# Another order for the opening of a fused adapter and feed-forward kernel, with one split on GpSimd and one residual added by TensorE

## The chip, the core and the metric

The kernel runs on one NeuronCore of a Trainium2 chip. The metric is the device time of one execution in microseconds (us). Five engines work side by side, each through its own instructions in order: TensorE (PE in the rows; its weight loads are PEld), VectorE (DVE), ScalarE (ACT), GpSimd (POOL) and SyncE (SP), which here only issues transfers. They meet through semaphores: an instruction counts one up when it ends, another engine waits until the count is reached.

## What is computed

Two blocks follow each other on x of 2 batches, 2048 tokens and 512 features, all in float32:

```python
# block 0: adapter, one expert of 16 per batch
hidden = gelu(x @ down_W.T + down_b)                     # 512 -> 128
hidden = hidden @ Wsel.T + bsel + domain_emb[idx]        # 128 -> 128, Wsel chosen by the batch's id
x1 = layernorm(hidden @ up_W.T + up_b + x) * ln_gamma + ln_beta      # 128 -> 512
# block 1: feed-forward, one expert of 8 per batch
h = gelu(x1 @ Wi_b + bi_b)                               # 512 -> 2048
y = layernorm(h @ Wo_b + bo_b + x1) * gamma_b + beta_b   # 2048 -> 512
```

Where the id of a batch is out of range, block 0 uses `hidden` itself in place of the expert's output.

## The kernel before

**Split products.** TensorE works on operands of type `fp32r`. Each float32 operand is split into a rounded half (a copy to `fp32r`, mostly on ScalarE) and the remainder (source minus rounded half, on VectorE or GpSimd). A product is then three passes, rounded by rounded, rounded by remainder, remainder by rounded; the helper `three` issues them (lines 830 to 832). Nearly everything that TensorE reads thus has one instruction on ScalarE and one subtraction elsewhere in front of it.

**Tiles.** Eight tiles of 512 tokens, four per batch, each of four sub-tiles of 128 tokens. The feed-forward part runs in 16 chunks of 128 hidden features: `up_layer` makes a chunk of h, `down_layer` adds its product with Wo to `acc`. The adapter for the next tile is spread over the chunks of the present one.

**The fold.** Since nothing nonlinear stands between the expert and `up_W`, the kernel multiplies them once for each batch: `fold_product(b)` makes `fold_w[b]` from `exp_w` and `up_w`, in bank `ps_h[b]`. ScalarE takes its rounded half (`fold_round`, line 436) and VectorE its remainder (`fold_rest`, line 602). The biases are folded in the same way (`bias_product`), and `up_b` goes to all partitions by a product of ones with a row that is zero but for its first partition (line 952); VectorE copies the outcome to `up_b_raw` (line 720, semaphore `up_b_wide`), and GpSimd then adds it to the rows of x (`add_raw_bias`, line 347).

**The opening.** Tile 0 has no tile before it, so its adapter is a sequence of its own, written out by hand for each engine; there is no planner, and what stands in the code is the order on each engine. TensorE first runs identity products (`keep_warm`, numbers in `WARM`), then `first_down(0)` to `first_down(3)` (x times down_W in four parts; part j needs the remainder of x, `first_rest(j)`), `fold_product(0)`, and for each sub-tile s the adapter's product into `acc[:, s]`. VectorE adds the rows of x (`adapter_sum`, line 632), takes the statistics (lines 735 to 742), centers (746) and scales (753); GpSimd takes the inverse root (317). TensorE transposes the outcome (`turn(s)`, line 931), ScalarE rounds it (`x1t_round`, 440) and VectorE takes its remainder (`x1t_rest`, 652). As soon as sub-tiles 0 and 1 are there, the first four chunks are begun on half the tokens (`first_early(1)`, `early_products(c, 1)`), and finished when sub-tiles 2 and 3 have come. From there on the ordinary loop over chunks follows.

**Transfers.** SP issues nearly all of them in one order; ScalarE issues `down_W` and the first two parts of x transposed. What lands is waited for by a semaphore for each piece.

Of the kernel before, what the change touches and what calls it, by code (L numbers as in the profile page):

```python
# [21 lines left out]
ALU = mybir.AluOpType  # L22
# [5 lines left out]
P = 128  # L28
# [16 lines left out]
UP_AT, NORM_AT, TURN_AT, SPLIT_AT = (4, 6, 8, 10), (5, 7, 9, 11), (6, 8, 10, 12), (7, 9, 11, 13)  # L45
WARM = (4, 3, 4)
EARLY = 4
# [3 lines left out]
def adapter_ffn(nc, xT_d, x_d, ids_d, down_d, upW_d, exp_d, vec0_d, w_d, bi_d, vec1_d, out_d):  # L51
    with ExitStack() as ctx:
# [36 lines left out]
        one_row = rows[:, 1, 2, :]  # L89
        up_b_raw = rows[:, 1, 3, :]  # L90
        valid = sb("valid", [P, 3, BATCH])
        ids = sb("ids", [1, 4, BATCH], I32)
# [47 lines left out]
        down_landed, up_landed, up_b_landed = sem("down_landed"), sem("up_landed"), sem("up_b_landed")  # L140
        up_b_spread, up_b_wide, bias_copied = sem("up_b_spread"), sem("up_b_wide"), sem("bias_copied")
        exp_landed = [sem(f"exp_landed{b}") for b in range(BATCH)]
        vec0_landed = sem("vec0_landed")
# [55 lines left out]
        def _(sp):  # L199
            sp.dma_start(ids[:, 0:2, :], ids_d.rearrange("p (i b) -> p i b", b=BATCH)).then_inc(ids_landed, 16)  # L200
            sp.dma_start(up_raw, upW_d).then_inc(up_landed, 16)
            sp.wait_ge(const_ready, 4)
            sp.dma_start(one_row[0:1, :], vec0_d[:, 0, :]).then_inc(up_b_landed, 16)
            sp.wait_ge(idx_ready, 1)
# [10 lines left out]

            load_exp(0)
            first_xt(2)
            first_rows(0)
            load_exp(1)
            first_xt(3)  # L220
            first_rows(1)
            sp.dma_start(vec0[:, :, :], vec0_d[:, 1:3, :].to_broadcast([P, 2, D])).then_inc(vec0_landed, 16)
            first_rows(2)
# [22 lines left out]
            sp.wait_ge(up_b_wide, 1)  # L246
            sp.wait_ge(up_b_ready, 2)
            for s in range(SUB):
                sp.wait_ge(xb_ready, s + 1)
                sp.dma_start(rows[:, 1, s, :], x_d[1, s, :, :]).then_inc(rows_landed[s], 16)  # L250
# [43 lines left out]
        def _(pool):  # L294
# [61 lines left out]
            add_raw_bias(1)  # L356
            pool.wait_ge(first_split, 3)
            first_rest(3)
# [4 lines left out]
            inverse_root(0, 0, 1)  # L363
            wi_rest(0, 0)
            add_up_bias(0, 0, 3, 0)
            wi_rest(0, 1)
            inverse_root(0, 0, 2)
            wi_rest(0, 2)
            inverse_root(0, 0, 3)
            wi_rest(0, 3)  # L370
            wo_rest(0, 0)
# [3 lines left out]
            def tile(t, parity, bt, bu):  # L375
                more = bu is not None
                for c in range(CH):
                    if more or c + WI_AHEAD < CH:
                        wi_rest(*ahead(t, bt, bu, c + WI_AHEAD)[::2])
                    if c == 1 and isinstance(t, int) and t == 0:  # L380
                        up_bias(1)
                    if c in (1, 2, 3, 4):
                        if isinstance(t, int) and t == 0:
                            add_out_bias(0, 0, c - 1, 0)
                        else:
                            inverse_root(1, t - 1, c - 1)
                    if more and c in NORM_AT:
                        inverse_root(0, t + 1, NORM_AT.index(c))
                    if more or c + WO_AHEAD < CH:
                        wo_rest(*ahead(t, bt, bu, c + WO_AHEAD)[::2])  # L390
                    if more and c in (3, 4, 5, 6):
                        add_up_bias(t + 1, bu, c - 3, 1 - parity)
                    if more and c in SPLIT_AT:
                        add_out_bias(t + 1, bu, SPLIT_AT.index(c), 1 - parity)
                    if isinstance(t, int) and t == 0 and c == CH - 1:

                        pool.wait_ge(up_b_ready, 2)
                        pool.wait_ge(ffn_landed[1], 16)
# [7 lines left out]
        def _(act):  # L406
# [82 lines left out]
            def copy_bias(b, bank):  # L489

                act.wait_ge(bias_done, b + 1)
                act.activation(up_b[:, b, :], bank, ACT.Copy).then_inc(bias_copied, 1)

            act.wait_ge(up_landed, 16)
            act.activation(up_w[:, 0, :], up_raw, ACT.Copy).then_inc(up_w_hi, 1)
            first_round(0)
            first_round(1)
            expert_round(0)
            expert_bias(0)
            first_round(2)  # L500
            first_hidden(0, half_hi)
            fold_round(0)
            expert_round(1)
            first_round(3)
            copy_bias(0, acc[:, 3, :])
            expert_bias(1)
            first_hidden(2, hid_hi)
            wi_round(0, 0, 0)
            x1t_round(0, 0, 0)
            fold_round(1)  # L510
            wi_round(0, 0, 1)
            x1t_round(0, 1, 0)
            wi_round(0, 0, 2)
            wi_round(0, 0, 3)
            for c in range(WO_AHEAD):
                wo_round(0, 0, c)
            x1t_round(0, 2, 0)
            x1t_round(0, 3, 0)
# [31 lines left out]
        def _(dve):  # L550
# [159 lines left out]
            dve.wait_ge(flags_spread, 1)  # L710
            dve.tensor_copy(valid[:, 0:2, :], ps0[:, 1, 0:2 * BATCH].rearrange("p (i b) -> p i b", b=BATCH)).then_inc(valid_ready, 1)
            dve.wait_ge(up_w_hi, 1)
            dve.tensor_tensor(up_w[:, 1, :], up_raw, up_w[:, 0, :].bitcast(F32), ALU.subtract).then_inc(up_w_ready, 1)
            first_rest(0)
            first_rest(1)
            dve.wait_ge(exp_hi, 1)
            dve.wait_ge(valid_ready, 1)
            expert_rest(0)
            dve.wait_ge(up_b_spread, 1)
            dve.tensor_copy(up_b_raw, acc[:, 0, :]).then_inc(up_b_wide, 1)  # L720
            first_rest(2)
            dve.wait_ge(first_split, 3)
            dve.sem_inc(xt_split, 3)
            first_hid_rest(0, half_hi, half_split)
# [43 lines left out]
            x1t_rest(0, 0, 0)  # L768
            fold_rest(1)
            x1t_rest(0, 1, 0)  # L770
# [3 lines left out]
            first_center(2)  # L774
            adapter_sum(0, 3, 0, acc_part(3))
            first_scale(2)
# [50 lines left out]
        def _(pe):  # L827
# [45 lines left out]
            def first_down(j):  # L873
                if j < 3:
                    pe.wait_ge(first_split, j + 1)
                else:
                    pe.wait_ge(xt_split, j + 1)
# [86 lines left out]
            first_down(2)  # L964
            first_down(3)
            fold_product(1)
            turn(0)
            adapter_up(0, 0, 2, acc[:, 2, :])
            turn(1)
            pe.wait_ge(bias_copied, 1)  # L970
            adapter_up(0, 0, 3, acc[:, 3, :])

            first_early(1)
            pe.wait_ge(fold_split, 2)
            for c in range(1, EARLY - 1):
# [9 lines left out]
            def tile(t, parity, bt, bu):  # L985
                more = bu is not None
                for c in range(CH):
# [9 lines left out]
                    if more and c in (0, 1):  # L997
                        adapter_down(t + 1, 2 * c)
                        adapter_down(t + 1, 2 * c + 1)
                    if more and c in UP_AT:  # L1000
                        s = UP_AT.index(c)
# [60 lines left out]
```

## Time and profile before

| | us |
|---|---|
| median of 3 runs | 768.83 (768.16 to 769.0) |
| the profiled execution | 767.69 |
| span of its trace | 765.9 |
| TensorE busy in the span | 755.4 (99%) |
| VectorE, GpSimd, ScalarE busy | 514.1, 466.9, 348.9 |

The page's slices of the span show TensorE at 9 tenths or more in all but the first and the last of 40 slices, and the chain that ended last is TensorE for 97% of the span. The profiled execution is 1.1 us below the median; 1.8 us of it lie outside the span of the trace. A busy time counts from an instruction's start to its end, and successive products overlap, so the pace of TensorE is read from start to start.

### The profile page before, as it was taken

The page shows a single profiled execution, that of the slowest core. Times are in us where ns is not written, and L with a number is a line of the kernel's source. Part 1 is how long each engine was busy: PE and PEld are TensorE (multiplying, and loading weights), DVE is VectorE, ACT ScalarE, POOL GpSimd, SP SyncE. Part 2 cuts the span into 40 slices and gives each one's busy share as a digit, 9 for nine tenths or more (in the row PEclk, how much of TensorE's full clock was granted, in tenths as well). Part 3 has the DMA queues.
Part 4 walks back from the last instruction along what each step waited for, and adds up shares of the span by engine and source line. Part 5 has one row for each costly group of instructions (what it writes and reads, how often), then busy time and mean ns, then how long its engine had stood idle before and what let it go on. Part 6 is the DMA issues. An engine that isn't in the chain of part 4 may idle for free.

```text
span 765.9 us, 9925 instructions
## 1 busy us (share of the span) xinstructions
PE 755.4 (99%) x3388; PEld 626.3 (82%) x3388; DVE 514.1 (67%) x1056; ACT 348.9 (46%) x609; POOL 466.9 (61%) x398
## 2 busy tenths in 40 slices
PE   8999999999999999999999999999999999999996
PEld 6888888888888888888888888888888888888885
DVE  7717855789458883689837888368873789545116
ACT  6554445434544444544454344454354444443440
POOL 5497564775648665395655955558653775646441
PEclk9999999999999999999999999999999999999999
DMA  8940000310012000246211300022000210001001
GB/s 313 393 154 1 1 0 13 112 41 1 1 67 86 14 1 0 69 142 257 88 50 69 97 1 1 1 97 69 1 1 1 68 42 1 0 15 42 0 1 55
DMA packets 17270, 45.36 MB, mean 59 GB/s; under 512 B 2115, under 2 KB 3395, under 8 KB 16324
## 3 DMA queue, kind: packets, MB, share of 16 engines
q1 hardware_dynamic: 16532, 43.94, 16.0%
q10 hardware_dynamic: 688, 0.79, 0.3%
q8 instruction: 27, 0.44, 0.2%
q14 instruction: 23, 0.19, 0.1%
HBM read 36.33 MB, written 8.39 MB: 58 GB/s over the span
## 4 chain that ended last, share of the span: by engine, by line
PE 97%; DVE 1%; POOL 0%; issue 0%; ACT 0%; POOLq 0%; DVEq 0%
PE acc L832 15%; PE acc L830 15%; PE acc L831 15%; PE ps_h L832 15%; PE ps_h L830 15%; PE ps_h L831 15%; PE ps L831 2%; PE ps L830 2%; PE ps L832 2%; PE ps_h L938 1%; DVE rows L753 0%; DVE acc L746 0%; DVE stats L735 0%; PE ps L931 0%; POOL up_b L352 0%
## 5 line engine op out<-in xcount | busy, mean ns | idle before, releaser
L306 POOL TENSOR_TENSOR wi<-w_raw,wi 128x512 fp32r<-128x512 f32 x128 | 168.0, 1313 | 242.9 <-ACT wi L446 242.3
L467 ACT ACTIVATE h<-ps_h,bi_now 128x512 fp32r<-128x512 f32 x110 | 75.9, 690 | 295.0 <-PE ps_h L832 295.0
L657 DVE TENSOR_TENSOR h<-ps_h,h 128x512 fp32r<-128x512 f32 x124 | 85.5, 690 | 167.0 <-ACT ps_h L468 166.0
L830 PE MATMUL acc<-wo,h 128*128 128x512 f32 x504 | 196.1, 389 | 0.0
L831 PE MATMUL acc<-wo,h 128*128 128x512 f32 x504 | 196.1, 389 | 0.0
L832 PE MATMUL acc<-wo,h 128*128 128x512 f32 x504 | 196.1, 389 | 0.0
L830 PE MATMUL ps_h<-x1t,wi 128*128 128x512 f32 (+1 forms) x504 | 195.3, 387 | 0.0
L831 PE MATMUL ps_h<-x1t,wi 128*128 128x512 f32 (+1 forms) x504 | 195.2, 387 | 0.0
L832 PE MATMUL ps_h<-x1t,wi 128*128 128x512 f32 (+1 forms) x504 | 195.2, 387 | 0.0
L312 POOL TENSOR_TENSOR wo<-w_raw,wo 128x512 fp32r<-128x512 f32 x126 | 162.9, 1293 | 0.0
L646 DVE STREAM_TRANSPOSE ps<-rows 32x128 f32<-32x128 f32 x448 | 144.3, 322 | 5.7
L830 PEld LDWEIGHTS acc<-wo,h 128*128 128x128 f32 x504 | 94.6, 188 | 19.7
L832 PEld LDWEIGHTS acc<-wo,h 128*128 128x128 f32 x504 | 94.6, 188 | 19.7
L831 PEld LDWEIGHTS acc<-wo,h 128*128 128x128 f32 x504 | 94.6, 188 | 19.6
L831 PEld LDWEIGHTS ps_h<-x1t,wi 128*128 128x128 f32 x504 | 94.6, 188 | 19.4
L832 PEld LDWEIGHTS ps_h<-x1t,wi 128*128 128x128 f32 x504 | 94.6, 188 | 19.3
L830 PEld LDWEIGHTS ps_h<-x1t,wi 128*128 128x128 f32 x504 | 94.6, 188 | 19.3
L446 ACT ACTIVATE wi<-w_raw 128x512 fp32r<-128x512 f32 x128 | 80.4, 629 | 0.0
L455 ACT ACTIVATE wo<-w_raw 128x512 fp32r<-128x512 f32 x126 | 78.9, 627 | 0.0
L317 POOL TENSOR_TENSOR rstd<-var,neghalf 128x1 f32<-128x1 f32 x64 | 47.5, 742 | 44.0 <-DVE var L616 24.4
L468 ACT ACTIVATE ps_h<-ps_h,bi_now 128x512 f32<-128x512 f32 x112 | 73.1, 653 | 0.0
L624 DVE SCALAR_TENSOR_TENSOR rows<-rows,rstd,vec 128x512 f32<-128x512 f32 x28 | 47.7, 1704 | 14.3 <-POOL rstd L317 14.3
(157 smaller groups left out, 620.3 us busy)
## 6 DMA issues: line engine op xcount, KB each, us to landing
w_raw<-in_w SPq DMA_DIRECT2D x32, 512.0 KB, 9.0
rows<-in_x SPq DMA_DIRECT2D x32, 256.0 KB, 2.8
out<-rows SPq DMA_DIRECT2D x32, 256.0 KB, 2.0
xt_raw<-in_xT SPq DMA_DIRECT2D x7, 1024.0 KB, 4.8
vec<-in_vec SPq DMA_DIRECT2D x2, 768.0 KB, 8.3
xt_raw<-in_xT ACTq DMA_DIRECT2D x2, 256.0 KB, 4.6
xt_raw<-in_xT SPq DMA_DIRECT2D x2, 256.0 KB, 3.6
vec<-in_vec SPq DMA_DIRECT2D x1, 512.0 KB, 6.4
```

What stands on the lines that cost most here:

```text
L306: pool.tensor_tensor(slot[:, 1], w_raw[:, c, 0, :].rearrange("p (k i) -> p k i", k=KD), slot[:, 0].bitcast(F32), ALU.subtract).then_inc(wi ...
L312: pool.tensor_tensor(slot[:, 1], w_raw[:, c, 1, :], slot[:, 0].bitcast(F32), ALU.subtract).then_inc(wo_lo, 1)
L446: act.activation(wi[:, c % WI_RING, 0, :, :], w_raw[:, c, 0, :].rearrange("p (k i) -> p k i", k=KD), ACT.Copy).then_inc(wi_hi, 1)
L455: act.activation(wo_slot(t, c)[:, 0, :], w_raw[:, c, 1, :], ACT.Copy).then_inc(wo_hi, 1)
L467: act.activation(h_slot(t, c)[:, 0, :], bank, ACT.Gelu, bias=bias)
L468: act.activation(bank, bank, ACT.Gelu, bias=bias).then_inc(gelu_done, 1)
L624: dve.scalar_tensor_tensor(out=row(s), in0=part(s), scalar=rstd[blk][:, s:s + 1], in1=beta, op0=ALU.mult, op1=ALU.add).then_inc(done, 1)
L646: last = dve.transpose(dst, src)
L657: dve.tensor_tensor(h_slot(t, c)[:, 1, :], hidden_bank(t, c), h_slot(t, c)[:, 0, :].bitcast(F32), ALU.subtract).then_inc(h_split, 1)
L830: pe.matmul(out, left[0], right[0], start=start, stop=False)
L831: pe.matmul(out, left[0], right[1], start=False, stop=False)
L832: return pe.matmul(out, left[1], right[0], start=False, stop=stop)
```

## The change

SP loads the row of `up_b` before `up_W`, and the first rows of x before parts 2 and 3 of x transposed; gamma and beta come from an array that already has 128 equal rows. One warm-up product follows the one on the flags, in place of three. VectorE copies `up_b_raw` before the remainders of x and `up_W`, and leaves the remainder of part 2 to GpSimd, that of fold 1 to GpSimd, and the sum of sub-tile 3. For fold 1 ScalarE makes a second, unrounded copy in SBUF (`fold_copy`), and GpSimd subtracts in chunk 1 of tile 0. The rows of sub-tile 3 are added on TensorE, by a product of the identity with them in float32. TensorE runs `turn(0)` before `fold_product(1)`. ScalarE rounds `up_W` after part 0 of x, and parts 2 and 3 after fold 0; its bias chain of batch 1 moves back. The core of the diff:

```diff
-WARM = (4, 3, 4)
+WARM = (4, 1, 4)
+        fold_copy = rows[:, 1, 0, :]
...SyncE
-            sp.dma_start(up_raw, upW_d).then_inc(up_landed, 16)
             sp.wait_ge(const_ready, 4)
-            sp.dma_start(one_row[0:1, :], vec0_d[:, 0, :]).then_inc(up_b_landed, 16)
+            sp.dma_start(one_row[0:1, :], vec0_d[0:1, 0, :]).then_inc(up_b_landed, 16)
+            sp.dma_start(up_raw, upW_d).then_inc(up_landed, 16)
...
             load_exp(0)
+            first_rows(0)
+            first_rows(1)
             first_xt(2)
-            first_rows(0)
+            first_xt(3)
             load_exp(1)
-            first_xt(3)
-            first_rows(1)
-            sp.dma_start(vec0[:, :, :], vec0_d[:, 1:3, :].to_broadcast([P, 2, D])).then_inc(vec0_landed, 16)
+            sp.dma_start(vec0[:, :, :], vec0_d[:, 1:3, :]).then_inc(vec0_landed, 16)
...
             sp.wait_ge(up_b_ready, 2)
+            sp.wait_ge(fold_split, 2)
...GpSimd
-            pool.wait_ge(first_split, 3)
+            first_rest(2)
             first_rest(3)
...
             wi_rest(0, 0)
+            wi_rest(0, 1)
             add_up_bias(0, 0, 3, 0)
-            wi_rest(0, 1)
+            wi_rest(0, 2)
             inverse_root(0, 0, 2)
-            wi_rest(0, 2)
+            wi_rest(0, 3)
             inverse_root(0, 0, 3)
-            wi_rest(0, 3)
...
                     if c == 1 and isinstance(t, int) and t == 0:
                         up_bias(1)
+                        pool.wait_ge(fold_copied, 1)
+                        pool.tensor_tensor(fold_w[:, 1, 1, :], fold_copy, fold_w[:, 1, 0, :].bitcast(F32),
+                                           ALU.subtract).then_inc(fold_split, 1)
...ScalarE
+            first_round(0)
             act.wait_ge(up_landed, 16)
             act.activation(up_w[:, 0, :], up_raw, ACT.Copy).then_inc(up_w_hi, 1)
-            first_round(0)
             first_round(1)
             expert_round(0)
             expert_bias(0)
-            first_round(2)
             first_hidden(0, half_hi)
             fold_round(0)
             expert_round(1)
+            first_round(2)
             first_round(3)
             copy_bias(0, acc[:, 3, :])
-            expert_bias(1)
             first_hidden(2, hid_hi)
             wi_round(0, 0, 0)
             x1t_round(0, 0, 0)
+            wi_round(0, 0, 1)
             fold_round(1)
-            wi_round(0, 0, 1)
+            act.wait_ge(up_w_ready, 1)
+            act.activation(fold_copy, fold_bank(1), ACT.Copy).then_inc(fold_copied, 1)
             x1t_round(0, 1, 0)
...VectorE
+            dve.wait_ge(up_b_spread, 1)
+            dve.tensor_copy(up_b_raw, acc[:, 0, :]).then_inc(up_b_wide, 1)
+            first_rest(0)
             dve.wait_ge(up_w_hi, 1)
             dve.tensor_tensor(up_w[:, 1, :], up_raw, up_w[:, 0, :].bitcast(F32), ALU.subtract).then_inc(up_w_ready, 1)
-            first_rest(0)
             first_rest(1)
             dve.wait_ge(exp_hi, 1)
             dve.wait_ge(valid_ready, 1)
             expert_rest(0)
-            dve.wait_ge(up_b_spread, 1)
-            dve.tensor_copy(up_b_raw, acc[:, 0, :]).then_inc(up_b_wide, 1)
-            first_rest(2)
...
-            fold_rest(1)
             x1t_rest(0, 1, 0)
...
-            adapter_sum(0, 3, 0, acc_part(3))
+            dve.wait_ge(up_done, 4)
+            dve.sem_inc(sum_ready[0], 1)
...TensorE
             first_down(2)
             first_down(3)
+            turn(0)
             fold_product(1)
-            turn(0)
             adapter_up(0, 0, 2, acc[:, 2, :])
             turn(1)
             pe.wait_ge(bias_copied, 1)
-            adapter_up(0, 0, 3, acc[:, 3, :])
+            three(acc[:, 3, :], [hid[:, i, 3 * P:4 * P] for i in (0, 1)], [fold_w[:, 0, i, :] for i in (0, 1)], True, False)
             first_early(1)
-            pe.wait_ge(fold_split, 2)
+            pe.wait_ge(xb_ready, 4)
+            pe.matmul(acc[:, 3, :], ident[:, :], rows[:, 0, 3, :], start=False, stop=True).then_inc(up_done, 1)
+            pe.wait_ge(fold_copied, 1)
...
+                    if c == 4 and isinstance(t, int) and t == 0:
+                        pe.wait_ge(fold_split, 2)
```

On VectorE, the opening before stands in this order, from the check of the ids to the first sum; L711 copies the flags, L713 and L587 are the remainders of `up_W` and of x, L702 that of the expert, L720 is the copy of `up_b_raw`:

```order
L711 COPY valid<-ps 128x4
L713 TENSOR_TENSOR up_w<-rows,up_w 128x512
L587 TENSOR_TENSOR x1t<-xt_raw,x1t 128x2x256 x2
L702 SCALAR_TENSOR_TENSOR exp_w<-exp_raw,valid,exp_w 128x128
L720 COPY rows<-acc 128x512
L587 TENSOR_TENSOR x1t<-xt_raw,x1t 128x2x256
L592 TENSOR_TENSOR hid<-ps,hid 128x256
```

And in the changed kernel, where the lines are those of its own code (L721 is the copy, L595 and L724 the remainders, L710 the expert):

```order
L719 COPY valid<-ps 128x4
L721 COPY rows<-acc 128x512
L595 TENSOR_TENSOR x1t<-xt_raw,x1t 128x2x256
L724 TENSOR_TENSOR up_w<-rows,up_w 128x512
L595 TENSOR_TENSOR x1t<-xt_raw,x1t 128x2x256
L710 SCALAR_TENSOR_TENSOR exp_w<-exp_raw,valid,exp_w 128x128
L600 TENSOR_TENSOR hid<-ps,hid 128x256
```

The copy has moved from behind the remainders and the expert to ahead of all four, and the third remainder of x has left the engine.

Further on VectorE, from the scaling of sub-tile 1 (L753) to that of sub-tile 2, before:

```order
L753 SCALAR_TENSOR_TENSOR rows<-acc,rstd,vec 128x512
L652 TENSOR_TENSOR x1t<-ps,x1t 128x4x128
L602 TENSOR_TENSOR fold_w<-ps_h,fold_w 128x512
L652 TENSOR_TENSOR x1t<-ps,x1t 128x4x128
L632 TENSOR_TENSOR acc<-acc,rows 128x512
L735 BN_STATS stats<-acc 128x6
L740 BN_AGGR mv<-stats 128x2
L742 TENSOR_SCALAR var<-mv 128x1
L746 SCALAR_TENSOR_TENSOR acc<-acc,mv,vec 128x512
L632 TENSOR_TENSOR acc<-acc,rows 128x512
L753 SCALAR_TENSOR_TENSOR rows<-acc,rstd,vec 128x512
```

And after the change, over the same stretch (L760 scales, L660 is the remainder of the transposed sub-tile, L640 the sum):

```order
L760 SCALAR_TENSOR_TENSOR rows<-acc,rstd,vec 128x512
L660 TENSOR_TENSOR x1t<-ps,x1t 128x4x128 x2
L640 TENSOR_TENSOR acc<-acc,rows 128x512
L742 BN_STATS stats<-acc 128x6
L747 BN_AGGR mv<-stats 128x2
L749 TENSOR_SCALAR var<-mv 128x1
L753 SCALAR_TENSOR_TENSOR acc<-acc,mv,vec 128x512
L760 SCALAR_TENSOR_TENSOR rows<-acc,rstd,vec 128x512
```

The fold's remainder and the second sum are gone from between them.

## Rows read from the trace of the kernel before

**Rows 1.** Busy us (count) in stretches: length, PE, PEld, DVE, ACT, POOL, clock, DMA.

```profile
16.20:28.00 11.80, 9.36 (x61) 7.42 (x59) 10.80 (x22) 6.25 (x13) 9.46 (x10) 1.00 1.03 413
...
36.40:200.00 163.60, 163.60 (x723) 135.47 (x722) 112.37 (x246) 76.72 (x135) 108.50 (x90) 1.00 0.12 41
```

**Rows 2.** TensorE's waits of the whole span: total us, times, longest.

```profile
PE acc L830 <- POOL wi L306: 1.0, 1, 1.0
PE acc L830 <- DVE hid L592: 0.7, 1, 0.7
PE ps L931 <- DVE rows L753: 0.6, 2, 0.4
```

**Rows 3.** The chain that ended last, 12.7 to 30.2: start, us, what.

```profile
19.73 0.67 PE ps L931 x4
...
21.67 0.70 DVE acc L632
...
27.97 0.66 PE ps L931 x4
```

**Rows 4.** Timeline of TensorE at the start: start, us, instruction, count.

```profile
4.68 1.65 PE L938 MATMUL ps_h<-ident 128*128 128x128 f32 x6
6.12 1.21 PE L952 MATMUL acc<-rows 128*128 128x512 f32 x2
7.16 1.05 PE L938 MATMUL ps_h<-ident 128*128 128x128 f32 x8
...
9.49 0.40 PE L830 MATMUL ps_h<-up_w,exp_w 128*128 128x512 f32 x1
```

**Rows 5.** Timeline of VectorE in the opening.

```profile
4.78 0.16 DVE L711 COPY valid<-ps 128x4 f32<-128x4 f32 x1 [0.22 <-PE ps L949]
5.16 0.79 DVE L713 TENSOR_TENSOR up_w<-rows,up_w 128x512 fp32r<-128x512 f32 x1 [0.22 <-ACT up_w L495]
6.26 1.46 DVE L587 TENSOR_TENSOR x1t<-xt_raw,x1t 128x512 fp32r<-128x512 f32 x2 [0.30 <-ACT x1t L416]
7.63 0.35 DVE L702 SCALAR_TENSOR_TENSOR exp_w<-exp_raw,valid,exp_w 128x128 fp32r<-128x128 f32 x1
7.89 0.69 DVE L720 COPY rows<-acc 128x512 f32<-128x512 f32 x1
8.89 1.73 DVE L587 TENSOR_TENSOR x1t<-xt_raw,x1t 128x512 fp32r<-128x512 f32 x1 [0.31 <-ACT x1t L416]
```

**Rows 6.** Timeline of GpSimd over the same time.

```profile
5.05 1.38 POOL L334 TENSOR_SCALAR fold_w<-ident,valid 128x128 fp32r<-128x128 f32 x2 [2.94 <-DVE valid L711]
8.79 2.98 POOL L347 TENSOR_TENSOR rows<-rows 128x512 f32<-128x512 f32 x2 [2.37 <-DVE rows L720]
```

**Rows 7.** GpSimd's subtraction of tile 0's end, and two subtractions of VectorE beside it.

```profile
125.15 1.84 POOL L312 TENSOR_TENSOR wo<-w_raw,wo 128x512 fp32r<-128x512 f32 x1
125.16 0.68 DVE L581 TENSOR_TENSOR xt<-xt_raw,xt 128x512 fp32r<-128x512 f32 x1
125.75 1.78 DVE L581 TENSOR_TENSOR xt<-xt_raw,xt 128x512 fp32r<-128x512 f32 x1
```

**Rows 8.** Transfers issued from 3.3 to 4.5: count, size, us from issue to landing.

```profile
xt_raw<-in_xT SPq DMA_DIRECT2D x1, 256.0 KB, 3.8
rows<-in_x SPq DMA_DIRECT2D x1, 256.0 KB, 4.0
```

**Rows 9.** Timeline of VectorE, fold remainder and last sum of the opening.

```profile
20.19 0.68 DVE L602 TENSOR_TENSOR fold_w<-ps_h,fold_w 128x512 fp32r<-128x512 f32 x1
21.06 0.69 DVE L652 TENSOR_TENSOR x1t<-ps,x1t 128x512 fp32r<-128x512 f32 x1 [0.18 <-ACT x1t L440]
...
24.07 0.69 DVE L632 TENSOR_TENSOR acc<-acc,rows 128x512 f32<-128x512 f32 x1
```

**Rows 10.** Stretches at the end of the span, columns as in Rows 1.

```profile
760.00:763.90 3.90, 0.05 (x1) 0.00 (x0) 3.15 (x6) 0.00 (x0) 0.55 (x1) 1.00 0.18 67
763.90:765.90 2.00, 0.00 (x0) 0.00 (x0) 0.00 (x0) 0.00 (x0) 0.00 (x0) 0.59 0.35 131
```

More of the change, by code:

```diff
@@ L141, in adapter_ffn @@
         up_b_spread, up_b_wide, bias_copied = sem("up_b_spread"), sem("up_b_wide"), sem("bias_copied")
+        fold_copied = sem("fold_copied")
         exp_landed = [sem(f"exp_landed{b}") for b in range(BATCH)]
@@ L200, in _ @@
             sp.dma_start(ids[:, 0:2, :], ids_d.rearrange("p (i b) -> p i b", b=BATCH)).then_inc(ids_landed, 16)
+            sp.wait_ge(const_ready, 4)
+            sp.dma_start(one_row[0:1, :], vec0_d[0:1, 0, :]).then_inc(up_b_landed, 16)
             sp.dma_start(up_raw, upW_d).then_inc(up_landed, 16)
-            sp.wait_ge(const_ready, 4)
-            sp.dma_start(one_row[0:1, :], vec0_d[:, 0, :]).then_inc(up_b_landed, 16)
             sp.wait_ge(idx_ready, 1)
@@ L516, in _ @@
                 wo_round(0, 0, c)
+            expert_bias(1)
             x1t_round(0, 2, 0)
@@ L718, in _ @@
             expert_rest(0)
-            dve.wait_ge(up_b_spread, 1)
-            dve.tensor_copy(up_b_raw, acc[:, 0, :]).then_inc(up_b_wide, 1)
-            first_rest(2)
-            dve.wait_ge(first_split, 3)
-            dve.sem_inc(xt_split, 3)
+            dve.wait_ge(first_split, 2)
+            dve.sem_inc(xt_split, 2)
             first_hid_rest(0, half_hi, half_split)
@@ L873, in first_down @@
             def first_down(j):
-                if j < 3:
+                if j < 2:
                     pe.wait_ge(first_split, j + 1)
@@ L1044 @@
                                np.broadcast_to(np.asarray(L0_cond_down_b).reshape(1, A, 1), (E0, A, 1))], axis=2),
-        "vec0": np.stack([np.asarray(L0_cond_up_b), np.asarray(L0_cond_ln_gamma),
-                          np.asarray(L0_cond_ln_beta)]).reshape(1, 3, D),
+        "vec0": np.broadcast_to(np.stack([np.asarray(L0_cond_up_b), np.asarray(L0_cond_ln_gamma),
+                                          np.asarray(L0_cond_ln_beta)]).reshape(1, 3, D), (P, 3, D)),
         "w": np.concatenate([wi, wo], axis=3),
```

## The prediction

> **What bounds the kernel now.** The first view to read is who waited for whom, for TensorE over the whole span: after its start it has three entries, 1.0, 0.7 and 0.6 us [rows 2]. The second, busy time by stretch, says where these lie: TensorE works 9.36 of 11.80 us from 16.2 to 28.0 and 163.60 of 163.60 from 36.4 to 200 [rows 1]. All that follows is then one dense row of products, and whatever moves its beginning moves the end by the same amount. The third view, the chain that ended last, shows what the beginning hangs on: in the opening it runs through VectorE's sums and scalings and comes back to TensorE for good at 27.97, with the transposes of sub-tile 3 (`turn(3)`) [rows 3]. So the question is when `turn(3)` can start. On the way there VectorE is the full engine: 10.80 us busy in those 11.80 [rows 1]. Ahead of it, the first thing that all else waits for is `fold_product(0)` at 9.49 [rows 4].
>
> **Until fold 0.** The front of the opening is a race of three engines.
>
> TensorE: two warm-up products go. The three in the row at 4.68 take until 6.12, so 0.48 each, and the four at 7.16 take 1.05 busy, about 0.22 from one to the next [rows 4]. The pace doubles between them; I read it as the lower of the two levels, 1.2 GHz, until about 6.5 and 2.4 GHz after, since the product at 6.12 (four times as many columns, so some 1.7 us at the slow pace and 0.9 at the fast) takes 1.21 with its tail. Two fewer bring that product to 5.16. It is then slow for 1.3 us, and ends at about 6.9 instead of 7.33. Its input, the row of `up_b`, is now issued ahead of the 256 KB of `up_W` and no longer behind them; it was no wait before, and I count none now.
>
> VectorE: before, it does the remainders of `up_W` (5.16), of x parts 0 and 1 (6.26, 1.46 for both) and of the expert (7.63) and then the copy of `up_b_raw` (7.89) [rows 5]. Now the copy is first, and it waits for TensorE until 6.9; from the flags' copy at 4.78 [rows 5] VectorE stands idle for two microseconds. The copy ends at 7.6. Four steps that used to be done by 7.98 come behind it. With nothing in their way they start 0.61 apart (the spacing of successive VectorE rows of 0.69, as 5.16 to 5.95 is one alone): part 0 until 8.2, `up_W` until 8.8, part 1 until 9.45, expert until 9.7. TensorE has `first_down(1)` (six products of half the usual width, 0.12 each, 0.7 in all) behind part 1, so fold 0 starts at 9.45 + 0.1 + 0.7 = 10.25 at best: **+0.7**.
>
> GpSimd: the copy releases `add_raw_bias(0)` and `(1)`. Before, they started at 8.79 [rows 6], when only the third remainder was left to VectorE, and that one took 1.73 in place of 0.69 [rows 5]. Now they start at 7.6 + 0.2 = 7.8, provided the rows of x are there: they are issued second after the expert, where part 2 of x stands now, which lands 3.8 after an issue behind 3.3 [rows 8]; so about 7.3, and 8.3 at the latest if they are last in that stretch of issues. Then three of VectorE's steps, all from SBUF and to SBUF, meet two of GpSimd's. What that costs is shown where two remainders of x meet one subtraction: the first ends at 125.84 and GpSimd, which had started at 125.15, takes 1.84; the second, from 125.75, ends at 127.53 after 1.78 [rows 7]. The two engines take turns, a whole instruction each: VectorE's second ends 1.69 after its first, not 0.61, so each turn that GpSimd gets costs VectorE 1.08. Here: part 0 until 8.2; GpSimd until 9.4; `up_W` until 9.9; GpSimd until 11.1; part 1 until 11.6; expert until 11.9. Fold 0 starts at 11.6 + 0.1 + 0.7 = 12.4, which is 0.7 + 2 x 1.08 = **+2.9** on 9.49.
>
> The Trainium skill (SBUF — State Buffer) says the pair of ports that VectorE and GpSimd share goes to one of them for a whole instruction, whoever starts first, and that a VectorE operation with two SBUF inputs is one that takes it; by that, too, the sum here is +2.9. One row does not look like it: the remainder of `up_W` at 5.16 took 0.79 although GpSimd's narrow product with the flags had begun at 5.05 and ran past it [rows 5, 6]. By that row each meeting would cost 0.1, and the sum would be +0.9. I take the 1.08: the row at 125 and the one at 8.89 have GpSimd operations of 512 elements, as here, and that at 5.05 has 128.
>
> **From fold 0 to turn(3).** The chain behind fold 0 is the one before: bias, fold halves, four sub-tiles. What it loses or gains:
>
> - The sum of sub-tile 3 leaves VectorE: the row at 24.07 takes 0.69 [rows 9], 0.6 in the spacing. **-0.6**, since VectorE is the chain there.
> - The remainder of fold 1 leaves it too, 0.68 at 20.19 [rows 9]. But the next step, at 21.06, waited 0.18 for ScalarE [rows 9], which waits for `turn(1)` at 19.73 [rows 3]; the remainder filled a gap that stays. **0**, at most -0.1.
> - The product of the identity: four float32 products of 128 columns take 0.9 at the fast pace [rows 4], so one of 512 takes 0.9. TensorE had 2.44 us idle in this stretch [rows 1]; its own work from `turn(1)` to the end of `turn(2)` stays ahead of VectorE. **0**, and 0.9 if that cover were gone.
> - That product waits for the rows of sub-tile 3, which GpSimd now adds behind two remainders of Wi, not one. Everything on GpSimd is shifted like the chain, and the statistics of sub-tile 3 come after a scaling that is later anyway: 0. But the inverse root of sub-tile 2 is now behind the third remainder of Wi, which is ready early; each is about 1.3, and I count that scaling as late by **+0.2** (0 to 0.4).
> - `turn(0)` ahead of `fold_product(1)`: the fold takes five products of 0.23 (163.60 us for 723 [rows 1]) and used to stand in front of it. With everything late by the same time the swap gives up to 0.6 earlier rounding of sub-tile 0, which is not on the chain: 0.
> - Parts 2 and 3 of x are rounded later and both remainders fall to GpSimd, two of 1.3; needed by `first_down(2)`, which follows three groups of products after fold 0, some 5 us: 0.
> - ScalarE's extra copy is ahead of the rounding of sub-tile 1, which waits for TensorE longer; ScalarE is busy 6.25 of 11.80 us there [rows 1]: 0.
> - gamma and beta from 128 real rows: nothing waited for them: 0.
>
> Sum: 2.9 - 0.6 + 0.2 = **+2.5** at `turn(3)`.
>
> **After turn(3)** the products are the same, dense ones. GpSimd has 1.3 more in chunk 1, with 163.60 - 108.50 = 55.1 us idle to 200 [rows 1]; fold 1 is wanted in chunk 4, some 12 us later; SP's rows for tile 1 wait for it, 1.3 later, and are wanted as late. The end of the kernel is untouched: 0.
>
> Against the profiled execution: 767.69 + 2.5 = 770.2. The median of the runs is 1.1 above it, and the likeliest place for such a spread is when TensorE's pace doubles. Before, where TensorE alone sets fold 0, a later doubling costs all of it; after, VectorE covers a part. So I take off 0.3: 768.83 + 2.2 = **771.0**.
>
> **Rivals.**
>
> 1. *No turns, or cheap ones*: the rows of x land after 8.8, or a meeting costs 0.1. Then +0.7 to +0.9 at fold 0, -0.6, and the root's 0.2 is covered: +0.3, **769.1**. For it the row at 5.16; against it [rows 7], and the landing would have to be 1.5 later than that of the transfer now in that place. It decides from a start of `add_raw_bias` behind 9.4.
> 2. *Faster*: the front is even (fold 0 near 9.5, because the product on `up_b` runs at the fast pace from the start and the copy ends at 6.3), and VectorE's chain keeps both removals, 1.2, plus 0.4 by the sooner start of TensorE: -1.6, **767.2**. Against it the gap at 21.06 [rows 9] and two microseconds of idle VectorE.
> 3. *The clock falls*: with turns, TensorE stands between `first_down(0)`, done at 9.0, and 11.7. The granted clock held through the waits of 1.0 [rows 2] and was found lower, 0.59 over the stretch, from 763.9 on, behind the last product at 760 [rows 10]; 2.7 lies between. If it falls, some 3 us of products go at half pace, of which half is covered by waits: +1.5 more, **772.5**. The Trainium skill (TensorE: Matmul & The Clock Gate, Part 1) has the array at the lower level unless recent activity releases it; no row here shows a wait of this length.
>
> **How the numbers follow.** Forecast with turns 0.64; rival 1 0.20; rival 2 0.08; rival 3 0.08. The range leaves out rival 2 and the upper part of rival 3, and takes in rival 1 and the forecast with its bounds (0 to 0.4 for the root, 0.9 for the identity's cover): 768.6 to 772.2. A comparison of this kernel can tell about 0.2%, 1.54 us, from no change. The forecast lies 2.2 above, but a late doubling takes it down to 1.5, so an eighth of it counts as no change: slower 0.56 + 0.08 = 0.64, same 0.08 + 0.20 = 0.28, faster 0.08.
>
> **What the changed profile would show.** Right: VectorE's copy at 6.9 behind an idle stretch; the remainders of `up_W` and of part 1 at about 1.7 to 1.8 each; GpSimd's two additions from 7.8 to 11.1; TensorE waiting 2.7 for VectorE ahead of `first_down(1)`; fold 0 at 12.4; `turn(3)` at 30.4; no wait on TensorE behind it. Wrong: the remainders at 0.69 (rival 1), `turn(3)` before 28, a wait on TensorE in chunks 0 to 4, or a granted pace of 0.45 for a 512-column product behind 11.7 (rival 3).

## The result and the profile after

The changed kernel takes 771.34 us as the median of 8 runs (769.86 to 772.99); the kernel before, run beside it, takes 768.08 (767.55 to 769.0). It is slower by 3.26 us, a ratio of 1.004 with a 95% interval of 1.0028 to 1.0053. The profiled execution took 772.19, with a span of 770.4 in place of 765.9.

The views are read in the order of the prediction. First TensorE's waits over the whole span, which answer to [rows 2] (total us, times, longest); the second line is the wait for the identity ahead of the first product, which the kernel before has too:

```profile
PE ps L837 <- DVE x1t L595: 2.3, 1, 2.3
PE ps_h L945 <- POOL ident L303: 2.2, 1, 2.2
PE ps L938 <- DVE rows L760: 1.2, 3, 0.7
...
```

The 2.3 us at L837 are new: `first_down(1)` waits for the remainder of x part 1. Next the timelines of VectorE and GpSimd in the opening, which answer to [rows 5, 6] (start, us, instruction, in brackets the idle time before it and what ended that):

```profile
7.22 0.69 DVE L721 COPY rows<-acc 128x512 f32<-128x512 f32 x1 [2.27 <-PE acc L959]
7.83 0.68 DVE L595 TENSOR_TENSOR x1t<-xt_raw,x1t 128x512 fp32r<-128x512 f32 x1
8.43 1.77 DVE L724 TENSOR_TENSOR up_w<-rows,up_w 128x512 fp32r<-128x512 f32 x1
10.12 1.74 DVE L595 TENSOR_TENSOR x1t<-xt_raw,x1t 128x512 fp32r<-128x512 f32 x1
11.79 0.34 DVE L710 SCALAR_TENSOR_TENSOR exp_w<-exp_raw,valid,exp_w 128x128 fp32r<-128x128 f32 x1
```

```profile
8.12 3.19 POOL L350 TENSOR_TENSOR rows<-rows 128x512 f32<-128x512 f32 x2 [1.88 <-DVE rows L721]
```

VectorE stands idle for 2.27 us, copies, does part 0 in 0.68, and then two remainders in 1.77 and 1.74 while GpSimd's two additions run from 8.12 to 11.31. Part 1 ends at 11.86; in the kernel before it ended at 7.72 [rows 5]. Then TensorE, which answers to [rows 4]:

```profile
5.27 1.91 PE L959 MATMUL acc<-rows 128*128 128x512 f32 x2
6.97 1.74 PE L945 MATMUL ps_h<-ident 128*128 128x128 f32 x8
...
9.32 0.28 PE L839 MATMUL ps<-x1t,down_w 128*128 128x256 f32 x1
11.92 0.58 PE L837 MATMUL ps<-x1t,down_w 128*128 128x256 f32 x1 [2.31 <-DVE x1t L595]
...
13.37 0.63 PE L837 MATMUL ps_h<-up_w,exp_w 128*128 128x512 f32 x1
13.79 0.63 PE L838 MATMUL ps_h<-up_w,exp_w 128*128 128x512 f32 x1
```

`fold_product(0)` starts at 13.37, against 9.49 before [rows 4]. And its products stand 0.42 apart, where [rows 1] gives 0.23: TensorE came out of its wait at half pace. The view by stretch says so directly (length, then busy us and count of PE, PEld, DVE, ACT and POOL, granted clock, DMA share, GB/s), in the form of [rows 1]:

```profile
5.00:7.00 2.00, 2.00 (x5) 0.97 (x5) 0.00 (x0) 0.79 (x2) 1.19 (x2) 1.00 1.01 319
...
8.60:11.80 3.20, 1.00 (x8) 0.77 (x6) 3.20 (x3) 0.10 (x1) 2.72 (x2) 1.00 1.03 348
11.90:13.40 1.50, 1.48 (x7) 1.48 (x8) 0.23 (x1) 0.00 (x0) 0.00 (x0) 0.50 1.04 400
13.40:14.40 1.00, 1.00 (x4) 0.81 (x4) 0.00 (x0) 0.79 (x2) 0.00 (x0) 0.50 1.00 410
14.40:15.40 1.00, 1.00 (x5) 0.76 (x4) 0.42 (x1) 0.02 (x1) 0.00 (x0) 0.58 1.07 438
15.40:16.40 1.00, 1.00 (x5) 0.53 (x4) 0.18 (x1) 0.81 (x3) 0.00 (x0) 1.00 0.99 401
...
39.00:200.00 161.00, 161.00 (x717) 133.50 (x717) 109.13 (x237) 76.06 (x132) 108.47 (x91) 1.00 0.11 39
```

The granted clock is 0.50, that is 1.2 GHz, from 11.8 or 11.9 to about 15.2, and 1.00 again after. (From 5 to 7 the column reads 1.00 although the products of the start go at half pace there, as their spacing shows; the start is read by spacing alone.) From 39 on TensorE is busy without a gap, as before. Last, the row that decides, `turn(3)`, which answers to the last of [rows 3]:

```profile
32.45 0.66 PE L938 MATMUL ps<-ident,rows 128*128 128x128 f32 x4 [0.67 <-DVE rows L760]
```

It starts at 32.45, against 27.97: +4.48, and the span grew by 4.5. Everything is lost ahead of `turn(3)`. That holds for all kernels below: in each of thirteen profiles in which the start of `turn(3)` can be read, the device time less that start is between 739.72 and 739.78. So every kernel is read by that one row.

### The profile page after: what moved, and what is told of

Same layout as the page of the kernel before. It is cut to its first block, busy times and chain, and to the rows that moved or that the text cites. A ratio compares the mean times of both kernels' runs of the same rounds, so it can differ in the third digit from the quotient of the medians.

```text
span 770.4 us, 9921 instructions
## 1 busy us (share of the span) xinstructions
PE 758.6 (98%) x3386; PEld 627.9 (82%) x3386; DVE 512.3 (67%) x1053; ACT 349.3 (45%) x610; POOL 468.6 (61%) x400
## 4 chain that ended last, share of the span: by engine, by line
PE 97%; DVE 1%; POOL 1%; issue 0%; ACT 0%; POOLq 0%; DVEq 0%
PE acc L839 15%; PE acc L838 15%; PE acc L837 15%; PE ps_h L838 15%; PE ps_h L839 15%; PE ps_h L837 15%; PE ps L837 2%; PE ps L838 2%; PE ps L839 2%; POOL wi L309 0%; PE ps_h L945 0%; POOL rows L327 0%; DVE x1t L595 0%; PE acc L959 0%; DVE up_w L724 0%
## 5 line engine op out<-in xcount | busy, mean ns | idle before, releaser
L837 PE MATMUL acc<-wo,h 128*128 128x512 f32 x504 | 196.1, 389 | 0.0
L837 PE MATMUL ps_h<-x1t,wi 128*128 128x512 f32 (+1 forms) x504 | 195.6, 388 | 0.0
L837 PEld LDWEIGHTS ps_h<-x1t,wi 128*128 128x128 f32 x504 | 94.6, 188 | 19.6 <-issue 0.2
L837 PEld LDWEIGHTS acc<-wo,h 128*128 128x128 f32 x504 | 94.6, 188 | 19.7
```

What stands on the lines that cost most here:

```text
L837: pe.matmul(out, left[0], right[0], start=start, stop=False)
```

## The experiments

The theory was the forecast's: the copy ahead of the remainders makes VectorE and GpSimd take turns, which holds up TensorE. The rival was that the place of the copy behind TensorE's product, the clock, or one of the other edits costs the time. Ratios are against the kernel before on the same chip. Its median was 768.08, 768.46 and 768.08 in the three comparisons, so a difference between medians of two comparisons is uncertain by about 0.4.

**The copy back.** One edit of the changed kernel, everything else of the change kept:

```diff
-            dve.wait_ge(up_b_spread, 1)
-            dve.tensor_copy(up_b_raw, acc[:, 0, :]).then_inc(up_b_wide, 1)
             first_rest(0)
...
             expert_rest(0)
+            dve.wait_ge(up_b_spread, 1)
+            dve.tensor_copy(up_b_raw, acc[:, 0, :]).then_inc(up_b_wide, 1)
```

> The changed kernel with one thing undone: VectorE's copy of up_b_raw stands behind the remainder of the expert again, as before the change. Theory (the copy's place makes VectorE idle, lets GpSimd's additions in between its remainders, and the wait that this makes on TensorE lets the clock fall): the remainders take about 0.7 each, TensorE has no wait over 1 us between first_down(0) and fold 0, fold 0 starts between 9.0 and 10.4, turn(3) between 27.0 and 28.3, and the time is 0.4 to 1.0 below the kernel before, so about 767.4 where before is 768.1. Rival (the loss lies in the other moves: later rounding of parts 2 and 3 of x, the identity's product, GpSimd's fuller queue): the time stays above 769.5 and turn(3) above 29.

Measured: 767.55 (767.0 to 767.79, 11 runs) against 768.46 (22 runs), ratio 0.9988 (0.9979 to 0.9997). VectorE and TensorE:

```profile
7.00 0.69 DVE L722 TENSOR_TENSOR up_w<-rows,up_w 128x512 fp32r<-128x512 f32 x1 [0.75 <-ACT up_w L502]
7.61 0.69 DVE L595 TENSOR_TENSOR x1t<-xt_raw,x1t 128x512 fp32r<-128x512 f32 x1
```

```profile
9.61 0.40 PE L837 MATMUL ps_h<-up_w,exp_w 128*128 128x512 f32 x1
...
27.82 0.66 PE L938 MATMUL ps<-ident,rows 128*128 128x128 f32 x4 [0.67 <-DVE rows L760]
```

The remainders are 0.69 again, fold 0 starts at 9.61 and `turn(3)` at 27.82. With its copy back in place the change is a small gain, 0.9 us. All of the loss, and a little more, hangs on where the copy stands.

**The additions later.** The copy stays first, but GpSimd waits for the last of the three remainders before it adds:

```diff
             pool.wait_ge(up_b_wide, 1)
+            pool.wait_ge(exp_w_ready, 1)
             add_raw_bias(0)
```

> The changed kernel with one wait more: GpSimd begins its two additions of the raw bias only when the remainder of the expert is done. The copy stays first on VectorE. Theory (turns cost 1.08 each, two of them): the remainders of up_W and of part 1 take 0.7 instead of 1.75 each, TensorE waits 0.2 to 1.2 ahead of first_down(1), the clock does not fall, fold 0 starts at 10.2 to 10.8, turn(3) at 28.1 to 28.7, and the time is 768.2 to 768.9 where before is 768.1. Rival (the place of the copy alone costs it, by VectorE's two idle microseconds, and the turns are small): the time stays at 770 or above.

Measured: 768.43 (767.93 to 768.59, 11 runs), ratio 0.9999 (0.999 to 1.0008).

```profile
7.10 0.69 DVE L722 COPY rows<-acc 128x512 f32<-128x512 f32 x1 [2.15 <-PE acc L960]
...
8.30 0.68 DVE L725 TENSOR_TENSOR up_w<-rows,up_w 128x512 fp32r<-128x512 f32 x1
8.91 0.68 DVE L596 TENSOR_TENSOR x1t<-xt_raw,x1t 128x512 fp32r<-128x512 f32 x1
```

```profile
10.46 0.40 PE L838 MATMUL ps_h<-up_w,exp_w 128*128 128x512 f32 x1
...
28.68 0.66 PE L939 MATMUL ps<-ident,rows 128*128 128x128 f32 x4 [0.67 <-DVE rows L761]
```

VectorE's order is that of the changed kernel and the copy still waits 2.15 us, yet the remainders take 0.68 each. So the 1.77 and 1.74 come from GpSimd's additions beside them. Against the copy put back, fold 0 is 0.85 later and the median 0.88: that is the price of the copy's place by itself. Against the changed kernel the median is 2.91 lower (3.29 if each is set against the kernel before that ran beside it): that is the price of the turns, with the fall of the clock that came with them.

**The gap filled.** To part the turns from the clock, TensorE runs eleven more identity products in its wait (a row counts two for each); nothing reads what they give:

```diff
             first_down(0)
+            keep_warm(11, ps_h[:, 1, :])
             first_down(1)
```

> The changed kernel with eleven identity products of 128 columns between first_down(0) and first_down(1), where TensorE waits 2.3 us for VectorE; they compute nothing that is used. Theory (the clock falls because of that wait and stays low over first_down(1) and fold 0): the granted clock stays at 1.00 behind 11.9, products of 512 columns start 0.23 apart there and not 0.43, the remainders of VectorE still take 1.75 each, fold 0 ends 1.4 to 1.6 earlier, and the median is 1.0 to 1.6 below the changed kernel's 771.3, with less spread. Rival (the clock fell by chance in the one profile and costs the median nothing): the median stays within 0.4 of 771.3, or is later by what the products take beyond the gap.

Measured: 770.73 (770.69 to 770.88, 6 runs), ratio 1.003 (1.0018 to 1.0043). TensorE, and the stretch behind the wait:

```profile
9.44 2.62 PE L945 MATMUL ps_h<-ident 128*128 128x128 f32 x22
...
12.74 0.39 PE L837 MATMUL ps_h<-up_w,exp_w 128*128 128x512 f32 x1
12.97 0.39 PE L838 MATMUL ps_h<-up_w,exp_w 128*128 128x512 f32 x1
...
30.98 0.66 PE L938 MATMUL ps<-ident,rows 128*128 128x128 f32 x4 [0.66 <-DVE rows L760]
```

```profile
11.90:13.40 1.50, 1.50 (x11) 1.38 (x10) 0.23 (x1) 0.46 (x2) 0.00 (x0) 1.00 0.94 348
```

VectorE's remainders are still 1.77 and 1.75, but the clock stays at 1.00, the products are 0.23 apart, and `turn(3)` is 1.47 earlier than in the changed kernel's profile. The median fell by only 0.6 (1.0 if each is set against the kernel before that ran beside it), where 1.0 to 1.6 were expected. The changed kernel's eight runs lie in two groups, four from 769.86 to 770.72 and four from 771.96 to 772.99, and its median falls between them; the six runs here lie within 0.2, at the upper edge of the lower group. Between this kernel and the one with the additions later lie 2.30 us: two turns, clock aside.

**The changed kernel again, twice.** No edit: the median lies 0.6 above the filled gap and the profiled execution 1.5, so two more executions were profiled.

> The changed kernel unaltered, for a second profile, because its runs lie between 769.9 and 773.0 and only one of them has a trace. Theory (the granted clock falls in TensorE's wait in some executions only): an execution near 772 has the 512-column products behind 11.9 spaced by about 0.45 and a clock of about 0.5 in that stretch, one near 770 has them spaced by 0.23 at a clock of 1.0. Rival (the spread is when the pace doubles at the start): the stretch behind 11.9 looks alike in both, and the time goes with the spacing of the identity products behind 7 (0.44 where late, 0.22 where early).

> The same kernel and the same two theories as in the second look, so that more than one execution stands beside the first: near 772 with a clock of about 0.5 behind 11.9, or near 770 with 1.0 there.

Measured: 771.88 and 772.88, one execution each. TensorE and two stretches of the first of them, where the clock falls later:

```profile
12.38 0.28 PE L837 MATMUL ps<-x1t,down_w 128*128 128x256 f32 x1
...
12.63 0.41 PE L839 MATMUL ps<-x1t,down_w 128*128 128x256 f32 x1
12.85 0.63 PE L837 MATMUL ps_h<-up_w,exp_w 128*128 128x512 f32 x1
...
32.10 0.66 PE L938 MATMUL ps<-ident,rows 128*128 128x128 f32 x4 [0.67 <-DVE rows L760]
```

```profile
11.90:13.40 1.50, 1.48 (x8) 1.39 (x9) 0.23 (x1) 0.32 (x1) 0.00 (x0) 0.72 1.03 381
...
15.40:16.40 1.00, 1.00 (x5) 0.75 (x3) 0.55 (x1) 1.00 (x3) 0.00 (x0) 0.71 1.02 418
```

And stretches of the second, where it falls sooner and comes back later:

```profile
8.60:11.80 3.20, 0.94 (x6) 0.77 (x6) 3.20 (x2) 0.29 (x1) 2.73 (x2) 0.88 1.05 362
11.90:13.40 1.50, 1.47 (x7) 1.47 (x8) 0.24 (x1) 0.00 (x0) 0.00 (x0) 0.50 1.04 411
...
16.40:17.40 1.00, 1.00 (x4) 0.81 (x3) 0.93 (x2) 1.00 (x3) 0.17 (x1) 0.50 1.07 411
17.40:19.00 1.60, 1.60 (x8) 1.28 (x7) 0.79 (x2) 0.27 (x1) 1.60 (x2) 0.86 1.04 410
```

The clock fell in all three profiles, and the time goes with where the slow stretch lies. A stretch that reads between 0.50 and 1.00 was slow for a part of it, which gives the ends: slow from about 12.6 to 16.0, so that most of `first_down(1)` still ran fast, 771.88; from about 11.8 to 15.2, 772.19; from about 11.0 to 17.9, 772.88. Against the filled gap's `turn(3)` at 30.98 the fall costs 1.12, 1.47 and 2.17. The rival, that the spread is the start of the fast pace, falls for these three: the eight identity products behind 6.97 took 1.74 in the first profile, then 1.91 and 1.36, so the longest execution sped up first. No profile shows an execution near 769.9; by the row that decides, its `turn(3)` would start at about 30.2, 0.8 before the filled gap's, and what makes that is open. Each run's mean granted clock over its whole span fits a fall in the upper group only, but doesn't settle it: it is 0.994 at 772.99 and 0.995 at 772.09, and 1.000 at 769.86, but 0.997 at both 769.91 and 772.19, since it also takes in the end of the span, where the clock is down as well [rows 10].

**The copy first, in the kernel before.** The other way round: the kernel before with the copy ahead of the remainder of `up_W`, and nothing else.

```diff
+            dve.wait_ge(up_b_spread, 1)
+            dve.tensor_copy(up_b_raw, acc[:, 0, :]).then_inc(up_b_wide, 1)
             dve.wait_ge(up_w_hi, 1)
...
-            dve.wait_ge(up_b_spread, 1)
-            dve.tensor_copy(up_b_raw, acc[:, 0, :]).then_inc(up_b_wide, 1)
             first_rest(2)
```

> The kernel before with one part of the change alone: VectorE's copy of up_b_raw ahead of the remainders of up_W, of x and of the expert. Theory: VectorE stands idle from 5 to over 7, then three of its steps alternate with GpSimd's additions; fold 0 starts at 12.9 or later, turn(3) at 31.2 or later, and the time is 3.0 to 5.0 above the kernel before, so 771.1 to 773.1. Rival (the loss needs the other moves, the reordered transfers above all): within 1 us of before.

> The kernel before with the copy alone ahead of the remainder of up_W, for a second profile: its profiled execution took 769.7 with the clock at 1.0 behind TensorE's wait of 1.2, the other four runs 772.0 to 772.5. Theory (the clock falls): an execution near 772.4 shows a granted clock of about 0.5 in the three us behind TensorE's longest wait in the opening, worth some 1.5, and the rest by two turns in place of one. Rival (two turns in place of one, without the clock): two remainders of 1.7 on VectorE and a clock of 1.0 throughout, about 770.9.

> The same kernel and the same two theories as in the second look of it: near 772.4 with a fallen clock behind TensorE's wait, or a clock of 1.0 with one turn near 769.7 and two near 770.9.

Measured: 772.34 (769.73, and four runs of 771.96 to 772.49), ratio 1.0051 (1.0037 to 1.0064). Two further executions took 769.83 and 770.32. GpSimd in the first profile, and VectorE, TensorE and two stretches of the last execution:

```profile
8.49 1.60 POOL L347 TENSOR_TENSOR rows<-rows 128x512 f32<-128x512 f32 x1 [2.26 <-DMA rows<-in_x]
11.60 1.29 POOL L347 TENSOR_TENSOR rows<-rows 128x512 f32<-128x512 f32 x1 [1.50 <-DMA rows<-in_x]
```

```profile
8.73 2.35 DVE L587 TENSOR_TENSOR x1t<-xt_raw,x1t 128x512 fp32r<-128x512 f32 x2
...
10.63 0.35 PE L830 MATMUL ps<-x1t,down_w 128*128 128x256 f32 x1 [2.25 <-DVE x1t L587]
...
12.13 0.40 PE L830 MATMUL ps_h<-up_w,exp_w 128*128 128x512 f32 x1
...
30.59 0.66 PE L931 MATMUL ps<-ident,rows 128*128 128x128 f32 x4 [0.41 <-DVE rows L753]
```

```profile
8.60:11.80 3.20, 1.17 (x10) 1.20 (x11) 3.20 (x5) 0.00 (x0) 1.60 (x2) 1.00 0.88 261
11.90:13.40 1.50, 1.50 (x10) 1.28 (x9) 0.28 (x2) 0.81 (x2) 1.21 (x1) 1.00 0.91 355
```

By the median, this one step moved makes the kernel before as slow as the changed one. Here only one turn is paid on the remainders in each profile (2.35 to 2.37 for two that take 1.29 alone), since the second rows of x land later. The last execution had a wait of 2.25 us, and the clock was 1.00 in it and behind it; the two others waited 1.18 and 1.19. What the four runs near 772.4 did isn't shown: a fall of the clock on top of 770.3 would fit by its size, but none of the three profiles has one, and two turns without a fall would stop at some 1.1 more than one. Their mean granted clock is 0.997 each, against 0.999 and 1.000 twice in the profiled executions, which fits a fall, but 0.997 also stands on record without one (the profile of the single warm-up product below). That stays open.

**The other edits, one by one, in the kernel before.** The identity product alone (the sum of sub-tile 3 off VectorE):

```diff
-            adapter_sum(0, 3, 0, acc_part(3))
+            dve.wait_ge(up_done, 4)
+            dve.sem_inc(sum_ready[0], 1)
...
+            pe.wait_ge(xb_ready, 4)
+            pe.matmul(acc[:, 3, :], ident[:, :], rows[:, 0, 3, :], start=False, stop=True).then_inc(up_done, 1)
```

> The kernel before with one part of the change alone: the rows of sub-tile 3 are added by a product of the identity on TensorE, and VectorE's sum of sub-tile 3 is gone. Theory (VectorE is the chain there): turn(3) comes 0.3 to 0.6 earlier than before at the same start of fold 0, and the time is 0.3 to 0.6 below the kernel before. Rival (TensorE, with 0.9 more to do, becomes the chain, or the wait for GpSimd's rows holds it): no change or up to 0.9 above.

Measured: 767.57 against 768.08 (33 runs), ratio 0.9996 (0.9987 to 1.0005): a gain of half a microsecond in the medians that the interval doesn't part from nothing. The chain that ended last explains its size:

```profile
23.95 1.26 POOL wi L306
...
25.26 0.39 PE acc L831
...
26.96 1.06 PE ps L932 x8
```

Both transposes go in one row, no longer waiting for VectorE; the third remainder of Wi on GpSimd is now what is late.

The fold's remainder on GpSimd, with ScalarE's copy and the waits that belong to it:

```diff
-            fold_rest(1)
...
+                        pool.wait_ge(fold_copied, 1)
+                        pool.tensor_tensor(fold_w[:, 1, 1, :], fold_copy, fold_w[:, 1, 0, :].bitcast(F32),
+                                           ALU.subtract).then_inc(fold_split, 1)
```

> The kernel before with one part of the change alone: the remainder of fold 1 on GpSimd in chunk 1 of tile 0, with ScalarE's second copy. Theory (the remainder filled a gap of VectorE's that stays): within 0.3 us of the kernel before, and no wait on TensorE behind the opening. Rival (VectorE is full, so each step taken off it shortens the chain): 0.6 below.

Measured: 767.94, ratio 0.9998 (0.9989 to 1.0007): no difference that these runs can tell.

Two warm-up products fewer:

```diff
-WARM = (4, 3, 4)
+WARM = (4, 1, 4)
```

> The kernel before with one part of the change alone: one warm-up product in place of three behind the product on the flags. Theory (before, TensorE's own row of products sets the start of fold 0): fold 0 starts 0.4 to 0.6 earlier at the same time of the clock's rise, and the time is 0.3 to 0.6 below the kernel before. Rival (fewer products make the clock rise later): 0 to 1 above.

Measured: 767.66, ratio 0.9993 (0.9984 to 1.0002): a few tenths at most by the median, which the interval doesn't part from nothing either. The new order of the transfers, of ScalarE's steps and of `turn(0)`, and GpSimd's other remainders, were not run alone; with all of them in place and the copy put back the kernel gained 0.9.

**A version that beats both.** The copy back, and the last four warm-up products left out (`WARM = (4, 1, 0)`), since `first_down(0)` is ready sooner there:

> The changed kernel with the copy of up_b_raw back behind the expert's remainder, and the four warm-up products ahead of first_down(0) taken out. Theory (TensorE is what fold 0 waits for in that kernel, and the products ahead of it fill nothing): fold 0 starts 0.3 to 0.6 earlier than with them, and the time is 0.2 to 0.6 below that kernel's 767.55, so 767.0 to 767.3. Rival (the clock rises later without them, or falls in the gap that they filled): the same or up to 1.5 above 767.55.

Measured: 767.19 (766.96 to 767.86, 11 runs), ratio 0.9988 (0.9979 to 0.9997). It is 0.9 below the kernel before and 4.15 below the changed one; from the copy put back alone (ratio 0.9988 too) the intervals don't part it. Fold 0 starts at 9.45 and `turn(3)` at 27.66, each 0.16 sooner than with the four products, where 0.3 to 0.6 were expected for fold 0.

## Why the prediction was right, and where it was not

**Direction, place and the main mechanism, the turns, were right.** The time of 771.34 lies within the range, near the forecast of 771.0. The level hides a miss in the difference: forecast +2.2 on a median of 768.83, measured +3.26 on one of 768.08, since three runs had put the kernel before 0.75 too high. That the level came out within 0.4 is thus partly luck: a base that was too high made up for most of what the sum left out.

**TensorE's product and the copy:** forecast 6.9, measured 7.22. The product started at 5.27 in place of 5.16 and went at half pace to its end, 1.70 until the next row, where the prediction had it speed up after 1.3. (The copy starts at 7.22 and 7.23 in the two other profiles, whenever the products behind it speed up.) That is +0.3 on all that follows, of the size that the prediction took off again for a late doubling; it does cost.

**The turns:** forecast 1.7 to 1.8 for two remainders, part 1 done at 11.6 and the additions from 7.8 to 11.1; measured 1.77 and 1.74, 11.86, and 8.12 to 11.31. With the 0.3 taken off these agree to within 0.1. Between the kernel with the gap filled and the one with the additions held back lie 2.30 us, where two turns by [rows 7] are 2.16. The rule of the Trainium skill that the prediction weighed (SBUF — State Buffer, "SBUF: two separate sides") has the shared ports held for a whole instruction; these rows agree in the main. A turn costs VectorE 1.08, somewhat less than the 1.27 that one addition takes with VectorE mostly idle (2.54 or 2.55 for two). The other price, 0.1 a meeting from the row at 5.16, is refuted for operations 512 wide. Rival 1 needed either that price or late rows of x, and fell.

**The copy's place:** forecast +0.7 at fold 0 without turns; measured 0.85 between the two kernels that differ by it (10.46 and 9.61).

**From fold 0 to `turn(3)`:** forecast -0.6 for the sum, +0.2 for the root, 0 for the rest, so -0.4. Measured where the clock didn't fall: fold 0 +3.25 (12.74) and `turn(3)` +3.01 (30.98), so -0.24. The two gaps on VectorE read as forecast: in the changed kernel the fold's remainder leaves an idle 0.78 where it stood, and the root makes the scaling late by 0.27.

```profile
25.77 0.69 DVE L660 TENSOR_TENSOR x1t<-ps,x1t 128x512 fp32r<-128x512 f32 x1 [0.78 <-ACT x1t L446]
...
29.14 0.75 DVE L760 SCALAR_TENSOR_TENSOR rows<-acc,rstd,vec 128x512 f32<-128x512 f32 x1 [0.27 <-POOL rstd L320]
```

**The step that failed is the chance of rival 3.** "The clock falls" had 0.08, beside rows in which the clock had held through waits of 1.0 and none with a wait as long as the one forecast. TensorE's wait was forecast at 2.7 and came out at 2.31, and in all three profiles of the changed kernel the clock fell, and cost 1.1 to 2.2 (the prediction's price for it was 1.5). For the profiled execution it belonged into the sum: 2.5, and 0.35 for fold 0 at +3.25 in place of +2.9, and 0.16 for -0.24 in place of -0.4, and 1.47 for the fall make the 4.48 that the profiled execution lost. The rival's sign, half pace for 512-column products behind 11.7, was named and is what the profile shows. A wait of this length need not bring a fall: in the kernel before with the copy first one of 2.25 left the clock at 1.00. That the lower four of the changed kernel's runs went without a fall is likely by their times and not shown.

**Rival 2**, faster, needed the copy to end at 6.3; it began at 7.22.

## What to carry to other kernels

Before moving a step of VectorE forward, look at what it releases on GpSimd: when two engines then read and write SBUF side by side, each meeting here cost VectorE most of an instruction of the other (1.08 of 1.27), and moving the release behind VectorE's block of work took that away at no cost that shows. A wait of two microseconds on TensorE is to be priced at its length and, as a risk, at some products at half pace behind it (1.1 to 2.2 here); filling it with idle products took the second part, and the spread, away. Bundle no edits that together help by one microsecond with one that can cost three: alone, each is read from one row.

## What the runs showed of the hardware

- The granted clock fell to 0.50 in or just behind a wait of 2.1 to 2.3 us in three of three profiled executions of the changed kernel, and held at 1.00 behind one of 2.25 in another kernel. The moment of the fall moved between executions (about 11.0 and 11.8, within the wait, or 12.6, some 0.6 us after TensorE had taken up work at the fast pace), and so did its return (17.9, 15.2, 16.0). The Trainium skill (TensorE: Matmul & The Clock Gate, Part 1) says that the gate judges past activity in windows that run freely and don't start with the kernel; moments that shift like this agree with it.
- With the wait filled, six runs lie within 0.19 us; without, eight runs spread over 3.13. Part of a kernel's spread can thus come from one wait of TensorE.
- GpSimd's two additions took 3.19 beside VectorE's remainders and 2.54 or 2.55 with VectorE mostly idle, while VectorE's two remainders took 3.5 in place of 1.38: VectorE lost some three times as much as GpSimd.
- The start of the fast pace differs from execution to execution: the same eight identity products behind 6.97 took 1.74, 1.91 and 1.36.
